# Rows of an expert chunk interleaved over its four experts, and the copies of a routing weight as the outermost dimension of their DMA

## The diff under test

In every chunk the 128 rows go from "32 rows of expert 0, 32 of expert 1, ..." to "row 0 of the four experts, row 1 of the four, ...": the host packs the gate, up and down weights in that order, and VectorE widens the weights of the first two groups in it. The DMAs that read `spread` back now have the 32 copies outermost and the four experts second. Bytes, tiles, waits and the order of all steps stay.

```diff
-        wgt_wide, wb = sb("wgt_wide", [P, OB, WIDE, VW]), sb("wb", [P, NG, TOK])
+        wgt_wide, wb = sb("wgt_wide", [P, OB, WIDE // GE, P]), sb("wb", [P, NG, TOK])
...
-                    sp.dma_start(flat(wb[:, first:end, :]), weights.unsqueeze(1).to_broadcast([GE, VW, (end - first) * TOK])
+                    sp.dma_start(flat(wb[:, first:end, :]), weights.unsqueeze(0).to_broadcast([VW, GE, (end - first) * TOK])
                                  ).then_inc(spread_in[at[0]], 16)
...
-                        nc.vector.tensor_copy(wgt_wide[:, b], wgt[:, b, 0:WIDE].unsqueeze(2).to_broadcast([P, WIDE, VW])
-                                              ).then_inc(wide_done, 1)
+
+                        nc.vector.tensor_copy(wgt_wide[:, b].rearrange("p g (v e) -> p g v e", e=GE),
+                                              wgt[:, b, 0:WIDE].rearrange("p (g e) -> p g e", e=GE).unsqueeze(2).to_broadcast(
+                                                  [P, WIDE // GE, VW, GE])).then_inc(wide_done, 1)
...
-                            mm = pe.transpose(dst[:, g * TOK + b * P:g * TOK + (b + 1) * P], flat(wgt_wide[:, b, g * GE:(g + 1) * GE, :]),
+                            mm = pe.transpose(dst[:, g * TOK + b * P:g * TOK + (b + 1) * P], wgt_wide[:, b, g],
                                               identf[:])
...
-    gate_up = [np.asarray(w).reshape(NG, GE, DC, P, GR, VW).transpose(0, 3, 2, 4, 1, 5).reshape(NG, P, PIECE)
+    gate_up = [np.asarray(w).reshape(NG, GE, DC, P, GR, VW).transpose(0, 3, 2, 4, 5, 1).reshape(NG, P, PIECE)
                for w in (L0_ffn_gate_proj, L0_ffn_up_proj)]
-    down = np.asarray(L0_ffn_down_proj).reshape(NG, GE, GR, VW, D).transpose(0, 1, 3, 2, 4).reshape(NG, P, PIECE)
+    down = np.asarray(L0_ffn_down_proj).reshape(NG, GE, GR, VW, D).transpose(0, 3, 1, 2, 4).reshape(NG, P, PIECE)
```

## The program it belongs to

```python
x  = L0_attn_x                                  # (4, 512, 256) f32
xn = layernorm(x)
# attention: 16 heads of 16, one key/value head, rotary positions
qkv = xn @ w_attn;  q, k = rope(q), rope(k)
attn = softmax(q @ k.T * 16 ** -0.5) @ v @ w_out
# experts: 32 of width 96, the 8 largest router weights of each token, normalised to sum 1
w  = top8(softmax(xn @ gate_kernel));  w /= w.sum()
ffn = sum_e w[t, e] * ((silu(xn @ gate_proj[e]) * (xn @ up_proj[e])) @ down_proj[e])
out = x + attn + ffn
```

## The kernel as it stood

| | |
|---|---|
| median of 3 runs | 123.56 us (122.75 to 124.37) |
| profiled execution, its own time | 123.22 us |
| its span, slowest core (1) | 121.7 us |
| spans of cores 0 to 7 | 121.1, 121.7, 113.0, 112.6, 120.1, 118.4, 112.2, 113.1 us |
| mean granted clock of cores 0 to 7 | 0.826, 0.817, 0.970, 0.951, 0.816, 0.826, 0.954, 0.951 |
| TensorE busy | 111.2 us (91%) |
| VectorE, ScalarE, GpSimd busy | 49.1, 52.0, 58.2 us |

### One profiled run, no edit

The page is one execution under the profiler, slowest core; times in us unless marked ns, Lnnn a source line. Parts: engine busy times, 40 slices in busy tenths (PEclk is TensorE's granted clock), DMA queues, the critical chain, the costliest instruction groups (busy, mean ns, idle before and its releaser), DMA issues.

```text
span 121.7 us, 2345 instructions; the slowest of 8 cores (112.2 to 121.7 us)
## 1 busy us (share of the span) xinstructions
PE 111.2 (91%) x730; PEld 92.5 (76%) x730; DVE 49.1 (40%) x96; ACT 52.0 (43%) x81; POOL 58.2 (48%) x55
## 2 busy tenths in 40 slices
PE   4997999999999940999999999999999999999990
PEld 4995888889767930758898998585998897786960
DVE  0543783443277401604827534057600564020422
ACT  4003458421600009933923598763076467651100
POOL 3110663693920006999977429975067026242000
PEclk9999988888888887557888888888888888888888
DMA  1799996712999999620021000000000000000002
GB/s 50 92 284 364 311 332 194 148 73 64 212 199 172 177 304 363 205 98 26 0 71 59 5 0 0 5 0 0 0 0 5 0 3 0 8 0 0 0 0 86
DMA packets 5057, 11.90 MB, mean 98 GB/s; under 512 B 542, under 2 KB 1462, under 8 KB 5046
## 3 DMA queue, kind: packets, MB, share of 16 engines
q1 hardware_dynamic: 4902, 11.69, 35.5%
q10 hardware_dynamic: 144, 0.07, 0.2%
HBM read 11.47 MB, written 0.29 MB: 97 GB/s over the span
## 4 chain that ended last, share of the span: by engine, by line
PE 64%; DMA 25%; SPq 4%; issue 2%; ACT 1%; DVEq 1%; ACTq 0%; DVE 0%
PE acc L610 17%; DMA raw<-experts 15%; PE ups L631 10%; PE gates L631 10%; PE pv L735 7%; DMA w_raw<-w_proj 6%; PE ring L722 5%; DMA spread<-wT 4%; PE ring L712 4%; PE gates L622 3%; PE ring L701 2%; PE ups L622 2%; SPq L333 1%; SPq L325 1%; PE acc L657 1%
## 5 line engine op out<-in xcount | busy, mean ns | idle before, releaser
L285 POOL TENSOR_TENSOR e_lo<-raw,e_hi 128x768 fp32r<-128x768 f32 x12 | 21.8, 1822 | 17.2 <-ACT e_hi L395 17.2
L560 DVE TENSOR_REDUCE qa<-ring 128x2 fp32r<-128x1024 f32 x16 | 19.4, 1224 | 25.9 <-PE ring L712 25.9
L306 POOL TENSOR_TENSOR hid<-gu,wb 128x512 f32<-128x512 f32 (+1 forms) x12 | 14.8, 1229 | 15.2 <-DVE gu L584 8.7
L442 ACT ACTIVATE probs<-ring 128x1024 f32<-128x1024 f32 x16 | 15.9, 1022 | 3.9 <-PE ring L722 3.8
L576 DVE SCALAR_TENSOR_TENSOR sg<-th,gates 128x512 f32<-128x512 f32 (+1 forms) x13 | 8.3, 642 | 23.0 <-ACT th L465 23.0
L610 PE MATMUL acc<-raw_down,hid 128*128 128x256 f32 x48 | 16.1, 478 | 0.0
L395 ACT ACTIVATE e_hi<-raw 128x768 fp32r<-128x768 f32 x12 | 10.0, 842 | 13.2 <-DMA raw<-experts 12.8
L465 ACT ACTIVATE th<-gates 128x512 f32<-128x512 f32 (+1 forms) x13 | 7.3, 563 | 15.4 <-PE gates L631 14.1
L289 POOL TENSOR_TENSOR h_lo<-hid,h_hi 128x512 fp32r<-128x512 f32 x7 | 8.9, 1277 | 8.8 <-ACT h_hi L459 8.8
L712 PE MATMUL ring<-kTT,qT 64*128 64x512 f32 x32 | 8.1, 534 | 5.0 <-ACT qT L435 5.0
L610 PEld LDWEIGHTS acc<-raw_down,hid 128*128 128x128 f32 x48 | 10.7, 240 | 2.3 <-issue 0.6
(11 more groups left out here) (102 smaller groups left out, 198.6 us busy)
## 6 DMA issues: line engine op xcount, KB each, us to landing
raw<-experts SPq DMA_DIRECT2D x16, 384.0 KB, 10.6
raw_down<-experts SPq DMA_DIRECT2D x8, 384.0 KB, 14.3
wb<-spread SPq DMA_DIRECT2D x1, 640.0 KB
w_raw<-w_proj SPq DMA_DIRECT2D x1, 320.0 KB, 7.2
xs<-x SPq DMA_DIRECT2D x2, 128.0 KB, 2.8
xs<-x SPq DMA_DIRECT2D x1, 256.0 KB, 8.2
wo_raw<-w_out SPq DMA_DIRECT2D x1, 256.0 KB, 6.4
out<-xs SPq DMA_DIRECT2D x2, 128.0 KB, 1.8
```

The costliest lines, as they stand in the source:

```text
L285: on.tensor_tensor(e_lo[:, slot, :], raw_slot(k), e_hi[:, slot, :].bitcast(F32), ALU.subtract).then_inc(done, 1)
L306: on.tensor_tensor(of_unit(hid, u % HID_BUFS, u), of_unit(gu, u % GU_BUFS, u), weights, ALU.mult).then_inc(done, 1)
L442: nc.scalar.activation(probs[:, q % 2, 2 * pair:2 * pair + 2, kbs, :].rearrange("p h k t -> p h (k t)"), bank(("sT", q, n))[:], ACT.Exp, s ...
L560: nc.vector.tensor_reduce(qa[:, n % 2, head:head + 2, M_AT].bitcast(F32R), bank(("S", q, n))[:], AX.X, ALU.max, negate=True).then_inc(ring ...
```

## Forecast, written ahead of the run

TensorE was taken to run nearly all the time, stopped by a transfer where the change acts. 123.6 minus 7.6 (stop 5.0, slow stretch 2.6) plus 1 taken back gave 117.0 us, range 113.8 to 120.3 us.

## Timing with the edit

The edit saved 5.3% of the run time.

The changed kernel takes 116.95 us (median of 10 runs, 116.37 to 117.26) against 123.45 us before (median of 10, 121.64 to 124.49): ratio 0.947, 95% interval 0.939 to 0.955, so faster by 5%. The profiled execution took 116.37 us and its slowest core spans 114.8 us.

A forecast was written before the change was run, and what follows sets the result against it.

The forecast's parts named there:

- The engine that waits is three steps away: Loads queue behind the two copies; ScalarE waits 12.8 us for one, TensorE 5.0 us for the qT ScalarE owes it.
- The load was to land before ScalarE needs it: First expert-weight load behind the copies: landing near 34 us, at the latest near 38, before ScalarE needs it.
- The stop: TensorE's wait for qT, owed by ScalarE behind a late load; forecast to go entirely, 5.0 us.
- the slow stretch behind it: TensorE behind the stop at clock 0.52, 0.50 and 0.71 instead of 0.81; forecast to go, 2.6 us.
- The deduction of 1 us: About 1 us taken back: GpSimd, continuously busy from 48 to 60 us, and ScalarE make TensorE wait elsewhere for shorter times.
- the copies would take 2 us: The two routing-weight copies, 32 outermost, take all 16 engines: 768 KB at about 370 GB/s, 2 us.
- The lowered rate: All DMA at about 185 GB/s until 44 us, then over 380; read as load shares behind copies on few engines.
- The strongest way to the other side: Same-row reads are slow: copies hold 16 engines as long, first load after 46 us, 124 to 127 us; no separate chance.
- The interleaving: Interleaved rows change the order inside tiles that keep their shape, and no matmul; given nothing.

## Review

### Why the prediction was right, and what it had missed

**The cause, shown.** The two copies that spread the routing weights (128 KB and 640 KB) had an outermost dimension of four and ran on 4 of the 16 DMA engines; the large one took 14.2 us. Each load of expert weights issued behind them had shares on those same four engines and was not complete before. With 32 copies outermost they run on 16 engines, and the large one takes 4.7 us on the core that sets the time. The changed kernel took 116.95 us against 123.45 us. In the old layout, with each copy cut by expert so that it ran on 16 engines, the kernel took 116.85 us against 123.19 us for the kernel before. With two of the loads issued ahead of the large copy, which stayed on four engines, the first of them was in use at 34.05 us instead of 45.69 us, and the wait moved to the first load behind the copy. An added, unneeded copy of 512 KB on four engines took the changed kernel back to 120.94 us (122.93 us for the kernel before).

**The engine that waits is three steps away, and this step held.** The forecast let ScalarE wait for the first load behind the copies, and TensorE for ScalarE. ScalarE waited 12.8 us for that load, owed TensorE qT (the queries of attention, turned) behind it in its program order, and TensorE stopped for 5.0 us. After the change TensorE's wait for qT is gone. The load was to land before ScalarE needs it, which it did not: ScalarE still waits 2.6 us, but at a point where TensorE has work.

**The stop and the slow stretch behind it held, the second a little too large.** The forecast gave 5.0 us for the stop and 2.6 us for three stretches of 3 us at a clock of 0.52, 0.50 and 0.71 instead of 0.81. Followed by the starts of the same matmuls in both kernels, the stop is worth 5.1 us (from 0.5 us behind to 4.6 us ahead) and the slow stretch 2.3 us (from 4.6 to 6.8 us ahead). The forecast had counted the first stretch as all busy, though TensorE was busy for 2.15 of its 3 us: (2.15 x 0.29 + 3 x 0.31 + 3 x 0.10) / 0.81 = 2.3 us. TensorE had stood idle from 43.8 to 48.85 us, and the clock of 51 to 54 us was 0.50, the lower of its two levels (1.2 of 2.4 GHz); without the idle time it stays at 0.81.

**The deduction of 1 us had a wrong reason.** It was to come from GpSimd and ScalarE, said to make TensorE wait elsewhere. They don't: once the clock is back, the changed kernel is 6.8 us ahead, and it still is at the last matmul (started at 111.28 us instead of 118.11 us). What went the other way is 0.5 us, and it lies ahead of the change: the core that sets the time now starts the 61st matmul at 15.17 us, the one that set it before at 14.63 us, and the eight cores start it from 13.99 to 17.82 us now and from 13.76 to 15.75 us before. I take it for a difference between cores and not for an effect of the change, as the copies are issued at 26 us only. The sum: 5.1 + 2.3 - 0.5 = 6.9 us, from 121.7 to 114.8 us of span; the medians lie 6.5 us apart. That the forecast of 117.0 us came so near to 116.95 us is partly luck: without the deduction, whose reason was wrong, it would have been 116.0 us.

**That the copies would take 2 us was wrong.** The forecast divided 768 KB by 370 GB/s. The large one alone lasted 2.9 to 4.7 us on the eight cores, and 7.4 us from issue to landing on the core that sets the time, because packets with a median of 201 ns had a mean of 393 ns. The first load behind the copies was in use at 36.09 us; forecast was a landing near 34 us, at the latest near 38 us.

**The lowered rate was explained too simply.** Loads queued behind four engines explain why none is complete, but not why all 16 engines together moved 185 GB/s. The load packets took 279 ns in the median instead of 121, and the large copy's own 465 ns instead of 201. It is not the repeated reading: with 128 different rows read in place of four rows 32 times, the plateau stayed and the time was 124.95 us. It is at least in part the writing: an extra copy on four engines to all partitions brought the load packets to 231 ns, one to 16 partitions left them at 121 ns. This lengthened the large copy beyond the 6.8 us that 640 KB would take at the 97 GB/s or so that the four engines moved while they worked alone (an estimate). It is not needed for the loss, as the extra copies to 16 partitions or to HBM, beside which the median load packet took its usual 121 ns, cost as much time.

**The strongest way to the other side** (the reads of the same four rows are slow, so that on 16 engines too the first load lands after 46 us) did not come about: the changed kernel reads the same rows as often, its large copy took 4.7 us, and the first load was in use at 36.09 us. Whether these reads make the long packets that are left stays open.

**The interleaving was rightly given nothing:** copies cut by expert, in the old layout, gain as much (116.85 us), and the changed kernel is 0.5 us behind both at the 61st matmul and at the last one ahead of the stop.

### What to carry to other kernels

Look at the outermost dimension of both sides of a DMA, also of a source that is read again and again: four there meant four DMA engines here, and the loads issued behind such a copy were complete only after it. The signs in the profile were a DMA busy share of two tenths at 91 to 98 GB/s while the copy was alone (over 370 GB/s once it was through), 4 packets of 4 bytes for a DMA instead of 16, and loads behind it that took 18.7 us from issue to landing instead of 10.8. If the layout can't be changed, cut the DMA so that each part has more copies outermost, as four copies by expert with 32 outermost did, or put the loads that are needed first ahead of it, which brought about half of the gain here (120.05 us against 123.19 us, with a verdict that stays unclear).

### What was not expected of the hardware

Four engines writing to all 128 partitions slow the load packets of the twelve others, from 121 to 279 ns in the median, and their own from 201 to 465 ns, though alone they moved 91 to 98 GB/s, a quarter of what all 16 reach. A copy of 512 KB by four engines to all partitions brings the load packets to 231 ns; the same copy confined to 16 partitions leaves their median at 121 ns, yet it lasts as long (10.5 us), since about a third of its packets take over 250 ns (mean 273 ns, median 159 ns). Why these are long is open.
